# Loads of the next attention unit issued as 13 pieces over two steps instead of all at once

### Which function is being tuned?

```python
B, S, E = 4, 2048, 256;  H, D = 16, 16;  F = 704
q, k, v = (split_heads(x @ W + b) for W, b in ((Wq, bq), (Wk, bk), (Wv, bv)))
bias = slopes[:, None, None] * (pos[None, :] - pos[:, None])
scores = einsum('bhqd,bhkd->bhqk', q, k) / sqrt(D) + bias
ctx = einsum('bhqk,bhkd->bhqd', softmax(scores), v)
x = layernorm(x + merge_heads(ctx) @ Wo + bo)
gate, up = fp4(x) @ fp4(w_gate).T, fp4(x) @ fp4(w_up).T
x = layernorm(x + fp4(silu(gate) * up) @ fp4(w_down).T)
```

### What was edited?

The loads of unit u + 1 become 13 DMAs: six of the query stack and six of the key stack, 16 rows (256 KB) each, and the constant query rows (96 KB). Piece n waits until 8n score ticks of unit u are done, so that they are issued over the first one and a half steps; SyncE issues them in between its stores, in order of time. Its loop over the units is unrolled in Python. The total of bytes stays.

```diff
+QUERY_PARTS = (0, 1, 2, 0, 1, 0)
+KEY_PARTS = (0, 0, 0, 1, 1, 2)
+PIECES = 13
+PIECE_TICKS = 2 * HG
...
-        FIRST_LOADS, REST_LOADS, UNIT_LOADS = 11 * 16, 5 * 16, 10 * 16
+        FIRST_LOADS, REST_LOADS, UNIT_LOADS = 11 * 16, 5 * 16, PIECES * 16
...
-                def load(u, par):
-                    load_queries(u, par, 0, S, loaded)
-                    load_keys(u, par, loaded)
+                def load_piece(u, n, first):
+                    part = lambda name, p: scratch[name][bass.ds(u + 1, 1), p:p + 1].rearrange("u p (d h) t -> (u p d) (h t)", h=HG)
+                    half = bass.ds((u + 1) % 2 * ROW, ROW)
+                    if not (first and n == 0):
+                        sp.wait_ge(score, 4 * TICKS * u + PIECE_TICKS * n)
+                    if n < 6:
+                        sp.dma_start(qst[n * D:(n + 1) * D, half], part("q", QUERY_PARTS[n])).then_inc(loaded, 16)
+                    elif n == 6:
+                        sp.dma_start(qst[6 * D:K_MAX, half],
+                                     io["qrows"][bass.ds((u + 1) % NG, 1)].rearrange("g r t -> (g r) t")).then_inc(loaded, 16)
+                    else:
+                        n = n - 7
+                        sp.dma_start(kst[n * D:(n + 1) * D, half], part("k", KEY_PARTS[n])).then_inc(loaded, 16)
...
                 def four_steps(u, first, last):
-                    if not last:
-                        if not first:
-                            sp.wait_ge(score, 4 * TICKS * u)
-                        load(u + 1, (u + 1) % 2)
                     for i in range(4):
                         it, j = 2 * u + i // 2, i % 2
+                        at = i * TICKS // PIECE_TICKS
+                        early, late = range(max(at - 1, 0), at + 2), range(at + 2, at + 7)
+                        if not last:
+                            for n in early:
+                                if n < PIECES:
+                                    load_piece(u, n, first)
                         if not (first and i == 0):
                             store_ctx(*((it, 0) if j else (it - 1, 1)))
+                        if not last:
+                            for n in late:
+                                if n < PIECES:
+                                    load_piece(u, n, first)
                         if not (last and i == 3):
                             store_max(*after(it, j))
 
-                four_steps(0, True, False)
-                with sp.Fori(1, UNITS - 1) as u:
-                    four_steps(u, False, False)
-                four_steps(UNITS - 1, False, True)
+                for u in range(UNITS):
+                    four_steps(u, u == 0, u == UNITS - 1)
```

### What does the profiler show before the change?

One profiled execution on the slowest core, in us unless ns is written; L12 is line 12 of the kernel. 1 busy time (PEld: TensorE's weight loads), 2 busy tenths in 40 slices (PEclk: granted clock), 3 DMA queues, 4 the chain that ended last, 5 costly groups with the idle time before them and its releaser, 6 DMA issues. The chain is left out here.

```text
span 3766.0 us, 117960 instructions
## 1 busy us (share of the span) xinstructions
PE 3603.0 (96%) x44716; PEld 1849.0 (49%) x44716; DVE 3171.6 (84%) x3808; ACT 2655.1 (71%) x4945; POOL 576.6 (15%) x843
## 2 busy tenths in 40 slices
PE   9979999999998999999999999998999998999998
PEld 5514444444444444444354444444444435777776
DVE  7879898979897988898888979897989947888887
ACT  5628787878787878787787878787878883333433
POOL 0000000000000000000000000000000005777776
PEclk9969999999999999999999999999999998999999
DMA  7740202020202020111202020202020001111110
GB/s 207 188 69 5 40 5 39 6 40 5 39 5 40 5 40 15 30 27 19 39 5 39 5 40 5 39 5 40 5 39 7 5 5 48 42 39 40 42 40 24
DMA packets 103720, 129.59 MB, mean 34 GB/s; under 512 B 42604, under 2 KB 95492, under 8 KB 100252
## 3 DMA queue, kind: packets, MB, share of 16 engines
q1 hardware_dynamic: 103334, 123.41, 16.3%
HBM read 80.91 MB, written 41.94 MB: 33 GB/s over the span
## 5 line engine op out<-in xcount | busy, mean ns | idle before, releaser
L722 DVE TENSOR_REDUCE slot_max<-max_bank 128x1 f32<-128x1024 f32 x2048 | 2419.2, 1220 | 387.0 <-PE max_bank L545 382.6
L711 ACT ACTIVATE probs<-ring 128x512 f32<-128x512 f32 x4096 | 2238.3, 599 | 552.9 <-PE ring L545 502.0
L545 PE MATMUL ring<-q_stack,k_stack 104*32 104x512 bf16 x16384 | 1518.7, 383 | 69.4 <-issue 62.9
L545 PE MATMUL max_bank<-k_stack,q_stack 102*32 102x512 bf16 x16384 | 1321.1, 386 | 28.9 <-DMA k_stack<-k_parts 20.5
L576 PE MATMUL pv_bank<-probs,v_step 128*32 128x512 f32 x8192 | 1097.7, 598 | 26.4 <-issue 26.2
L545 PEld LDWEIGHTS ring<-q_stack,k_stack 104*32 104x32 bf16 x16384 | 500.3, 95 | 714.9 <-ACT probs L711 277.2
L545 PEld LDWEIGHTS max_bank<-k_stack,q_stack 102*32 102x32 bf16 x16384 | 503.8, 97 | 658.2 <-issue 284.2
L528 POOL TENSOR_TENSOR v_step<-ones 128x64 f32<-128x64 f32 x64 | 19.6, 305 | 2760.8 <-PE pv_bank L576 2760.7
L576 PEld LDWEIGHTS pv_bank<-probs,v_step 128*32 128x32 f32 x8192 | 279.1, 111 | 199.7 <-issue 34.6
L943 PE MATMUL gu_bank<-gate_up_T,xqT 128*128 128x352 f32 x1024 | 328.4, 464 | 1.6 <-ACT xqT L1035 1.5
L943 PEld LDWEIGHTS gu_bank<-gate_up_T,xqT 128*128 128x128 f32 x1024 | 185.4, 190 | 97.5 <-ACT xqT L1035 12.9
(11 more groups left out here) (100 smaller groups left out, 2020.2 us busy)
## 6 DMA issues: line engine op xcount, KB each, us to landing
k_stack<-k_parts SPq DMA_DIRECT2D x96, 256.0 KB
q_parts<-parts_q SPq DMA_DIRECT2D x64, 192.0 KB, 2.9
k_parts<-parts_k SPq DMA_DIRECT2D x64, 192.0 KB, 3.1
q_stack<-q_parts SPq DMA_DIRECT2D x15, 768.0 KB
xT<-in_xT SPq DMA_DIRECT2D x16, 512.0 KB, 3.8
context<-ctxn SPq DMA_DIRECT2D x64, 128.0 KB, 2.0
ctx_in<-context SPq DMA_DIRECT2D x64, 128.0 KB, 2.1
x_in<-in_x SPq DMA_DIRECT2D x64, 128.0 KB, 2.1
```

What stands on the lines that cost most here:

```text
L545: mm = nc.tensor.matmul(out[32 * s:32 * s + 32, cols:cols + QC], lhs[0:rows, at + 32 * s:at + 32 * s + 32], rhs[0:rows, rhs_at:rhs_at + QC ...
L711: nc.scalar.activation(probs[:, t % (2 * HG), :], ring[RING_AT["score", t] % 3][:], ACT.Exp).then_inc(exped, 1)
L722: nc.vector.tensor_reduce(smax[:, n:n + 1], mbank[n % 2][:], axis=AX.X, op=ALU.max).then_inc(mslot, 1)
```

### What were the times without the change?

| what | value |
|---|---|
| time of the profiled execution | 3767.81 us |
| span in the profile | 3766.0 us |
| TensorE (PE) busy | 3603.0 us, 96% |
| VectorE, ScalarE, GpSimd busy | 84%, 71%, 15% |
| mean granted TensorE clock | 0.974 |
| score matmuls (L545, ring) | 251.4 to 3105.7 us |
| key loads, issues | 96 of 256 KB |
| loads of one unit | queries 768, 512 and 256 KB, constant rows 96 KB, keys 6 of 256 KB |
| data queue (q1) | 123.41 MB, 16.3% of 16 engines |
| instruction queue (q8) | 368 packets, 6.03 MB, 0.7% |

### What happened to the run time?

The kernel now needs 2.9% less time.

The changed kernel takes 3658.40 us (median of 4 runs, 3657.0 to 3659.95) against 3764.92 us before (4 runs, 3762.6 to 3776.43): a ratio of 0.9711, 95% interval 0.9698 to 0.9724. The profiled span falls from 3766.0 to 3656.7 us, the mean granted TensorE clock rises from 0.974 to 0.983, and TensorE is busy for 98% of the span. DMA bytes are the same, 123.41 MB in the data queue.

A forecast was written before the change was run, and what follows sets the result against it. TensorE was taken to bound the attention stage. Spreading the loads would win 15 x (9.2 - 1.5) = 115 us, so 3764 - 115 = 3649 us; it predicted 3648 us, range 3622 to 3700.

The forecast's parts named there:

- The reading that instruction fetches stand behind the burst, and that the clock falls because TensorE was idle: Attention stage, load burst at each unit start: instruction fetches wait behind it, TensorE idles, granted clock falls to 0.74 to 0.92.
- The loss of 9.2 us per load: Attention stage: 2855 us against 2717 without load losses, so 138 us lost over 15 loads, 9.2 us each.
- a dear one: Unit whose burst step took 55.3 us against 42.5 us: its loss of 12.8 us was called above the 9.2 average.
- three slices read as the burst's damage: Profile slices of one load burst: DMA share about 1, TensorE busy 2.15 and 1.95 us of 5, clock 0.74 to 0.92.
- The term that was mis-sized: Attention stage after the change: 1.5 us per unit left as loss for instruction fetches that meet a piece.
- The way to the other side: Attention stage: every piece stalls TensorE about 1.8 us, 24 us per unit instead of 9.2, about 3980 us; slower 0.04.

### Why was the prediction right, and which term was off?

**The main cause.** Before, SyncE put 3.1 MB of loads into the DMA queues at the start of each unit. TensorE's own instructions come through the same DMA engines, a 16 KB packet every 7.8 us (the packets name no engine, but with TensorE's program alone unrolled their number fell from 368 to 332); with the burst between them two packets lay 14 to 16 us apart, TensorE ran out of instructions, stood still for some 5 us and then worked at a granted clock of 1.2 GHz for some microseconds. The first step of a unit took 49.9 us instead of 42.5 us where nothing else disturbed it. With the loads left out from the second unit on, the old kernel took 3657.9 us (one run), and with the 13 pieces spread it takes 3658.4 us: spreading removed all that the loads cost, within a few microseconds. That the spacing does it, and neither the size of a DMA nor the unrolled SyncE, is shown by the same 13 pieces issued together: 3828.4 us.

**The reading that instruction fetches stand behind the burst, and that the clock falls because TensorE was idle**, held as far as it was tested. It was inferred from idle time with no releaser. The distances of the instruction packets show that fetches are late while the burst runs. A kernel whose burst only copies within DRAM and never touches the buffers stalls too: with 9.4 MB at each start of a unit it lost 46 us against no loads. That is less than half of what the 3.1 MB of loads cost, so what holds a fetch up in the burst stays open. The clock did fall after the idle began: in the third unit TensorE stopped at 614.6 us, and half speed was granted from 616.7 to 623.6 us. The Trainium skill, page "DMA: Bandwidth & Descriptors", section "Queues, rings and completion order", says that each DMA engine takes turns between its queues packet by packet. By that rule a fetch would be late by data packets in front of it and not by the whole burst; the trace agrees in so far as the late packet started at 616.16 us, while the burst went on to 627 us. It was 7.4 us late and a data packet mostly took 1.2 to 1.9 us, so one data packet in front of it would not make up the delay.

**The loss of 9.2 us per load**, from the distance of the maximum stores, was right in sum (138 us; unit by unit it is 142 us), but it was an average of two things. The unit whose first step was 12.8 us longer was called a dear one. It is one of six at which TensorE's loop jumps back, and a jump costs 5 us by itself. So one of the three slices read as the burst's damage, 780 to 785 us with TensorE busy for 2.15 us of 5, shows the jump: the idle time there, 779.9 to 782.9 us, begins before the first data packet at 780.4 us, and one of 2.8 us stands at the same jump with no loads at all. The slice at 790 us is the burst's.

**The term that was mis-sized** is the loss that remains after the change. The sum put it at 1.5 us per unit, 22 us, "for fetches that meet a piece". The pieces cost nothing: first steps without a jump are 42.5 us, and a stretch of 160 us with pieces in it has TensorE busy throughout. What remains is 33 us, 31 of them in the six jumps at 5.2 us each, which the kernel had before and keeps. The proof is TensorE's loop unrolled as well: 3626.2 us, 32 us less, with the first step of every unit from the second on at 42.5 us. So the gain came out at 107 us instead of 115. That the 22 us allowed and the 33 us found are near each other is luck: the allowance was for pieces, which cost nothing, and the sum had no term for the jumps. That a piece issued together with the jump made the jump dearer is not seen: with no loads the six steps average 47.2 us (45.4 to 48.9), with pieces 47.7 us (47.3 to 48.7). The Trainium skill, page "Runtime: NRT & Kernel Launch", section "Instruction fetch mechanics", says that a taken branch out of the fetched window forces a fetch of the target before work goes on. The trace agrees: about 3 us of idle time and a spell of lower clock at each jump.

**The way to the other side**, that every piece would catch a fetch and stall TensorE for 1.8 us, did not come about, since TensorE has a few microseconds of instructions in hand: gaps of 10.3 us cost nothing. It was nearer than the result looks. With the same pieces in groups of four, up to 1 MB each, the kernel took 3744.2 us (one run), and with all 13 at once it took 3828.4 us, more than before the change.

**Where the 109 us of the span came from**: 73 us less idle time without a releaser (92.0 to 19.1 us), and an estimated 36 us less lost to the clock, from its mean (0.974 to 0.983).

### What carries over to other kernels?

Where an engine stops with no releaser in the profile while the DMA engines are full, look at its instruction stream: a long straight program is itself a DMA customer. Large loads that are not urgent are then worth spacing: here 256 KB every 5.3 us, with the queue empty in between, cost nothing, groups of up to 1 MB cost 86 us, and all at once, in smaller DMAs than before, 170 us over the spaced pieces. Look for the same loss at jumps of a long loop: here one jump cost 5 us, and unrolling the loop removed it.

### What did the runs show of the hardware that was not expected?

- TensorE's instructions in hand are few. Gaps between instruction packets up to 10.3 us cost nothing, and one of 13.8 us stopped it for 3.9 us. Each jump back of TensorE's loop went with two packets more than a unit without one (24 against 22), which suggests that about two had been fetched ahead. The page "Runtime: NRT & Kernel Launch" of the Trainium skill, in the section "Instruction fetch mechanics", gives TensorE room for 2,048 instructions, eight packets, which at a packet per 7.8 us would carry it over some 60 us (an estimate from that page and this rate). The measurement decides: TensorE was dry at 614.6 us, 13.7 us after the start of the last packet before the late one. It shows how far ahead instructions were fetched here, not how large the buffer is.
- A late packet depends on what the burst is, not on its length alone. 3.1 MB into SBUF with DMAs of 48, 32 and 16 rows for the queries gave gaps of 14.0 to 15.9 us; the same bytes with all in 16 rows (and SyncE's loop unrolled) 18.1 to 20.2 us, and 61 us more in the kernel; 9.4 MB from DRAM to DRAM, which kept the engines full longer, 11.2 to 13.5 us. Why was not isolated.
- The same parts moved from DRAM to DRAM at about 300 GB/s (9.4 MB in 31 us; 347 GB/s in the best slice of 5 us), and from DRAM into SBUF at 142 GB/s with the DMAs of 48, 32 and 16 rows and 122 GB/s with all in 16 rows.
